# Two mixture-of-experts stages of a hybrid block: experts stacked on the partitions and merged with the layer norm ahead of them

## The edit

One function now runs the norm and the expert stage. VectorE runs the steps of group 0's gating after the norm's multiplies of chunks 9 to 27, and TensorE its logits between the norm's matmuls. The normed tokens are written to DRAM group by group and read back, chunk by chunk, as `rep`: the 32 channels of one image, copied to all four quarters of the partitions. Four experts stand on the four quarters, so that one image's 8 experts are two sides of 448 columns. VectorE multiplies both sides in one instruction of 896 columns, 4 for a chunk. The expert matmuls become 8 of 128 rows by 32 output columns for each chunk, each group of four writing the four quarters of one bank; the bias matmuls become 12 of 32 output columns. The split of the gates into three bf16 parts moves from VectorE to ScalarE (casts) and GpSimd (subtractions), the copy of a group's N for the logits is gone, and the loops are unrolled. The body of `gating` between its first and last lines is as before.

```diff
-FFN_COLS = dict(router=EQ, router_b=EQ, order=EQ, select=E_EXP * P, expert=E_EXP * P, expert_b=P, ident=P)
+STACK = P // C
+SIDES = E_EXP // STACK
+FFN_COLS = dict(router=EQ, router_b=EQ, order=EQ, select=E_EXP * P, expert=SIDES * C, expert_b=P, ident=P)
...
+def phase_ln_ffn(nc, name, X, N, PS, ln_const, const, tokens_d):
...
+    CHUNKS = G * NCH
+    REPS = 3
+    ACC_BANK, TURN_BANK, LOGIT_BANK = 4, 6, 7
+    DEPTH, VAR_BANK, VARS = 4, 4, 3
+    GATING_AT = NCH + 2
...
-        NG = ph.sb("NG", [P, T])
+        rep = ph.sb("rep", [P, REPS, QUAD, CH])
...
-        xe = ph.sb("xe", [P, XES, CH])
+        xe = ph.sb("xe", [P, 2, QUAD, SIDES, CH])
...
+            sp.dma_start(ln_cst[:, :], ln_const).then_inc(ln_loaded, 16)
             sp.dma_start(cst[:, :], const).then_inc(const_loaded, 16)
+
+            def spill(g):
+                sp.wait_ge(normed, NCH * (g + 1))
+                sp.dma_start(tokens_d[QUAD * g:QUAD * (g + 1)].rearrange("q c t -> (q c) t"), N[:, g, :]).then_inc(spilled, 16)
+
+            spill(0)
+            for k in range(CHUNKS):
+                g, c = divmod(k, NCH)
+                if k == REPS:
+                    for later in range(1, G):
+                        spill(later)
+                    sp.wait_ge(spilled, 16 * G)
+                if k == 0:
+                    sp.wait_ge(spilled, 16)
+                if k >= REPS:
+                    sp.wait_ge(gated, (k - REPS + 1) * QUAD)
+                src = tokens_d[QUAD * g:QUAD * (g + 1), :, c * CH:(c + 1) * CH].rearrange("q c t -> c q t")
+                for e in range(STACK):
+                    sp.dma_start(rep[C * e:C * e + C, k % REPS], src).then_inc(rep_loaded[k % REPS], 16)
 
         @block.tensor
         def _(pe):
             def logits(g, half):
-                pe.wait_ge(group_copied, g + 1)
+                if 2 * g + half > 0:
+                    pe.wait_ge(logits_moved, 2 * g + half)
                 for j in range(half * HB, half * HB + HB):
-                    mm = pe.matmul(PS[0:TT_TOK, j // HB, (j % HB) * EQ:(j % HB + 1) * EQ],
-                                   NG[:, j * TT_TOK:(j + 1) * TT_TOK], cst[:, at["router"]], start=True, stop=True)
+                    mm = pe.matmul(PS[0:TT_TOK, LOGIT_BANK, (j % HB) * EQ:(j % HB + 1) * EQ],
+                                   N[:, g, j * TT_TOK:(j + 1) * TT_TOK], cst[:, at["router"]], start=True, stop=True)
                 mm.then_inc(logits_ready, 1)
...
+            def spread_gates(k, q):
+                c, unit = k % NCH, k * QUAD + q
+                if q == 0:
+                    pe.wait_ge(gate_t_ready, k + 1)
+                if unit >= 2:
+                    pe.wait_ge(gated, unit - 1)
+                for side in range(SIDES):
+                    m = q * SIDES + side
+                    mm = pe.matmul(PS[:, 2 * (unit % 2) + side, 0:CH], sel16[0:3 * EQ, m * P:(m + 1) * P], gate_t[:, c * CH:(c + 1) * CH],
+                                   start=True, stop=True)
+                mm.then_inc(spread, 1)
+
+            def biases(k):
+                c = k % NCH
+                if k >= 2:
+                    pe.wait_ge(chunk_added, k - 1)
+                for a in range(3):
+                    for q in range(QUAD):
+                        side = slice(C * q, C * q + C)
+                        pe.matmul(PS[side, ACC_BANK + k % 2, 0:CH], eb_part[:, a, side], gate_t[:, c * CH:(c + 1) * CH], start=a == 0, stop=False)
+
+            def mix(k, side):
+                if side == 0:
+                    pe.wait_ge(gated, (k + 1) * QUAD)
+                for q in range(QUAD):
+                    mm = pe.matmul(PS[C * q:C * q + C, ACC_BANK + k % 2, 0:CH], cst[:, at["expert"]][:, C * side:C * side + C],
+                                   xe[:, k % 2, q, side, :], start=False, stop=side == SIDES - 1)
+                if side == SIDES - 1:
+                    mm.then_inc(mixed, 1)
...
+            for n in range(CHUNKS):
+                if n + 2 < CHUNKS:
+                    centre_chunk(n + 2)
+                if n + 1 < CHUNKS:
+                    var_chunk(n + 1)
+                if n == GATING_AT - 1:
+                    pe.wait_ge(const_loaded, 16)
+                    pe.wait_ge(normed, NCH)
+                    logits(0, 0)
+                if n == GATING_AT + 1:
+                    logits(0, 1)
...
+            pe.wait_ge(normed, CHUNKS)
+            turn(0, 0)
+            for q in range(QUAD):
+                spread_gates(0, q)
+            for k in range(CHUNKS):
+                g, c = divmod(k, NCH)
+                if g + 1 < G and c < 2:
+                    logits(g + 1, c)
+                for n in (2 * c + 1, 2 * c + 2):
+                    if n < NCH:
+                        turn(g, n)
+                if k + 1 < CHUNKS:
+                    if c == NCH - 1:
+                        turn(g + 1, 0)
+                    spread_gates(k + 1, 0)
+                    spread_gates(k + 1, 1)
+                biases(k)
+                mix(k, 0)
+                if k + 1 < CHUNKS:
+                    spread_gates(k + 1, 2)
+                mix(k, 1)
+                if k + 1 < CHUNKS:
+                    spread_gates(k + 1, 3)
...
+            def split(g):
+                act.wait_ge(gates_done, g + 1)
+                if g > 0:
+                    act.wait_ge(turned, g * NCH)
+                act.activation(parts[0], gates, ACT.Copy).then_inc(high_ready, 1)
+                act.wait_ge(rest_ready, 2 * g + 1)
+                act.activation(parts[1], rest, ACT.Copy).then_inc(high_ready, 1)
+                act.wait_ge(rest_ready, 2 * g + 2)
+                act.activation(parts[2], rest, ACT.Copy).then_inc(gates_ready, 1)
...
+                if n == GATING_AT + 14:
+                    exp_ratio(0)
+            split(0)
+            for g in range(G):
+                for c in range(NCH):
+                    act.wait_ge(turned, g * NCH + c + 1)
+                    act.activation(gate_t[:, c * CH:(c + 1) * CH], PS16[0:3 * EQ, TURN_BANK, 0:CH], ACT.Copy).then_inc(gate_t_ready, 1)
+                if g + 1 < G:
                     exp_ratio(g + 1)
-
-            exp_ratio(0)
-            with act.Fori(0, G - 1) as g:
-                group(g, True)
-            group(G - 1, False)
+                    split(g + 1)
...
+        @block.gpsimd
+        def _(pool):
+            for g in range(G):
+                pool.wait_ge(high_ready, 2 * g + 1)
+                pool.tensor_tensor(rest, gates, parts[0], ALU.subtract).then_inc(rest_ready, 1)
+                pool.wait_ge(high_ready, 2 * g + 2)
+                pool.tensor_tensor(rest, rest, parts[1], ALU.subtract).then_inc(rest_ready, 1)
...
-                link(dve.tensor_tensor(tmp[:, :, :], pick[0][:, :, :], pick[1][:, :, :], ALU.add))
-                yield
...
-                split = Link(dve, split_step, g * 4)
...
-                split(dve.tensor_copy(parts[0], gates))
-                yield
-                split(dve.tensor_tensor(rest, gates, parts[0], ALU.subtract))
-                yield
-                split(dve.tensor_copy(parts[1], rest))
-                yield
-                split(dve.tensor_tensor(rest, rest, parts[1], ALU.subtract))
-                yield
-                dve.tensor_copy(parts[2], rest).then_inc(gates_ready, 1)
...
+                dve.tensor_tensor(tmp[:, :, :], pick[0][:, :, :], pick[1][:, :, :], ALU.add).then_inc(gates_done, 1)
+
+            def add_chunk(k):
+                g, c = divmod(k, NCH)
+                dve.wait_ge(mixed, k + 1)
+                xc = X[:, g, c * CH:(c + 1) * CH]
+                dve.tensor_tensor(xc, xc, PS[:, ACC_BANK + k % 2, 0:CH], ALU.add).then_inc(chunk_added, 1)
+
+            ahead = gating(0)
+            for n in range(CHUNKS):
+                g, c = divmod(n, NCH)
+                dve.wait_ge(rstd_ready, n + 1)
+                dve.tensor_tensor(N[:, g, c * CH:(c + 1) * CH], PS[:, n % DEPTH, 0:CH], rstd[:, n % DEPTH, :], ALU.mult).then_inc(normed, 1)
+                if n >= GATING_AT:
+                    next(ahead, None)
+            assert next(ahead, None) is None
+            for k in range(CHUNKS):
+                g, c = divmod(k, NCH)
+                if c == 0:
+                    ahead = gating(g + 1) if g + 1 < G else iter(())
+                dve.wait_ge(rep_loaded[k % REPS], 16 * STACK * (k // REPS + 1))
+                if k >= 2:
+                    dve.wait_ge(mixed, k - 1)
+                for q in range(QUAD):
+                    unit = k * QUAD + q
+                    dve.wait_ge(spread, unit + 1)
+                    bank = 2 * (unit % 2)
+                    dve.tensor_tensor(xe[:, k % 2, q], rep[:, k % REPS, q:q + 1, :].to_broadcast([P, SIDES, CH]), PS[:, bank:bank + SIDES, 0:CH],
                                       ALU.mult).then_inc(gated, 1)
-                    if more and n == COPY_AT:
-                        copy_group(g + 1)
```

(158 more changed lines are left out.)

## The computation

```python
def _L2_ffn_ref(x, router_w, router_b, expert_w, expert_b):
    router_probs = jax.nn.softmax(x @ router_w + router_b, axis=-1)
    top_p, top_i = jax.lax.top_k(router_probs, K)
    top_p = top_p / jnp.sum(top_p, axis=-1, keepdims=True)
    expert_out = jnp.einsum('bnd,edc->bnec', x, expert_w) + expert_b
    gathered = jnp.take_along_axis(expert_out, top_i[..., None], axis=2)
    return jnp.einsum('bnk,bnkc->bnc', top_p, gathered)
...
t = t + _L2_ffn_ref(_ln_t(t), ...)     # _ln_t: layer norm over the 32 channels
t = t + _L3_attn_ref(_ln_t(t), ...)
t = t + _L3_ffn_ref(_ln_t(t), ...)
```

## Where the time went without the edit

| | |
|---|---|
| time, median of 3 runs | 5964.98 us (5963.15 to 5969.47) |
| the profiled execution's own time | 5962.43 us |
| its span | 5960.3 us |
| mean granted TensorE clock | 0.929 of full speed |
| TensorE matmul busy | 5075.2 us (85%) |
| VectorE busy | 4407.7 us (74%) |
| ScalarE busy | 2928.9 us (49%) |
| GpSimd busy | 313.1 us (5%) |
| DMA queue q1 | 158.13 MB, 10.4% of 16 engines' span |

### Its profile

How to read it: one execution, slowest core, us unless ns; L and a number is a source line. 1 busy time by engine, 2 the same in 40 slices (tenths; PEclk the granted TensorE clock), 3 DMA queues, 4 the chain that set the end, 5 groups by cost and what they waited for, 6 DMA issues and landing times. The chain is left out here.

```text
span 5960.3 us, 106877 instructions
## 1 busy us (share of the span) xinstructions
PE 5075.2 (85%) x43065; PEld 2316.2 (39%) x43065; DVE 4407.7 (74%) x7274; ACT 2928.9 (49%) x4592; POOL 313.1 (5%) x146
## 2 busy tenths in 40 slices
PE   4767766864999999999999976997999999997698
PEld 2444435631232333332333313443444444443344
DVE  7897775455887888887888814766888888886577
ACT  1323334540476666666666663024666666664300
POOL 0232210000000000000000001001000000001000
PEclk7887888986799999999999997998999999998799
DMA  1000000026000000000000001002111111113101
GB/s 51 2 2 2 2 2 24 22 66 178 1 12 23 20 15 15 14 15 28 15 15 15 15 23 45 0 23 71 28 40 37 37 29 40 34 28 78 39 0 44
DMA packets 59036, 171.08 MB, mean 29 GB/s; under 512 B 33024, under 2 KB 37120, under 8 KB 51968
## 3 DMA queue, kind: packets, MB, share of 16 engines
q1 hardware_dynamic: 57680, 158.13, 10.4%
q10 hardware_dynamic: 912, 6.69, 0.5%
HBM read 97.00 MB, written 67.57 MB: 28 GB/s over the span
## 5 line engine op out<-in xcount | busy, mean ns | idle before, releaser
L950 DVE TENSOR_REDUCE attn_block_max<-PS 128x1 f32<-128x448 f32 x2800 | 1549.3, 618 | 323.5 <-PE PS L852 319.2
L936 ACT ACTIVATE attn_probs<-PS,attn_sigma 128x896 f32<-128x896 f32 (+1 forms) x1456 | 1347.3, 975 | 633.8 <-PE PS L883 633.7
L852 PE MATMUL PS<-attn_keys,attn_queries 96*128 96x448 f16 x2800 | 1011.0, 368 | 74.7 <-DMA attn_queries<-queries_d 61.2
L883 PE MATMUL PS<-attn_queries,attn_keys 98*128 98x448 f16 x2800 | 952.6, 355 | 27.9 <-ACT attn_probs L936 24.1
L897 PE MATMUL PS<-attn_probs,attn_values 128*32 128x448 f32 x5600 | 750.4, 552 | 2.3 <-ACT attn_probs L936 2.3
L852 PEld LDWEIGHTS PS<-attn_keys,attn_queries 96*128 96x128 f16 x2800 | 272.9, 97 | 907.6 <-DVE attn_block_max L950 710.8
L2326 DVE TENSOR_TENSOR mamba_mix<-mamba_ex,mamba_gs 128x896 f32<-128x896 f32 x448 | 486.5, 1086 | 18.8 <-DVE mamba_xs L2305 11.0
L2109 ACT ACTIVATE mamba_ex<-PS 128x448 f32<-128x448 f32 x896 | 438.0, 540 | 113.4 <-PE PS L1960 112.4
L396 PE MATMUL PS<-ffn_xe,ffn_const 128*128 128x448 f32 x896 | 419.7, 552 | 20.9 <-DVE ffn_xe L533 19.8
L883 PEld LDWEIGHTS PS<-attn_queries,attn_keys 98*128 98x128 f16 x2800 | 260.0, 98 | 260.8 <-ACT attn_probs L936 128.5
L533 DVE TENSOR_TENSOR ffn_xe<-N,PS 128x448 f32<-128x448 f32 x448 | 266.7, 619 | 101.4 <-PE PS L387 79.2
(11 more groups left out here) (293 smaller groups left out, 7230.0 us busy)
## 6 DMA issues: line engine op xcount, KB each, us to landing
mamba_taps<-tokens_d SPq DMA_DIRECT2D x64, 392.0 KB, 6.9
out_d<-mamba_out SPq DMA_DIRECT2D x32, 392.0 KB
mamba_add_val<-out_d SPq DMA_DIRECT2D x16, 784.0 KB, 34.8
attn_keys<-keys_d SPq DMA_DIRECT2D x16, 588.0 KB, 5.2
attn_queries<-queries_d SPq DMA_DIRECT2D x16, 588.0 KB, 7.0
sums_d<-attn_result SPq DMA_DIRECT2D x16, 404.2 KB
values_d<-prep_vt SPq DMA_DIRECT2D x16, 400.0 KB, 4.3
attn_values<-values_d SPq DMA_DIRECT2D x16, 400.0 KB, 7.4
```

What stands on the lines that cost most here:

```text
L852: pe.matmul(ring_bank(n)[:, 0:CH], queries[u][0:PARTS, n // NCH * P:(n // NCH + 1) * P], keys[u][0:PARTS, n % NCH * CH:(n % NCH + 1) * CH] ...
L883: mm = pe.matmul(PS[:, 2 * ((s + u) % 2) + k % 2, 0:CH], keys[u][:, k * P:(k + 1) * P], queries[u][:, s // PAIRS * CH:(s // PAIRS + 1) * C ...
L936: act.activation(probs[:, (c + u) % 2, p % 4, 0:n, :], PS[:, bank:bank + n, 0:CH], ACT.Exp, scale=sigma[:, 0:1]).then_inc(probs_ready, 1)
L950: dve.tensor_reduce(block_max[:, n // NCH, n % NCH:n % NCH + 1], ring_bank(n)[:, 0:CH], AX.X, ALU.max).then_inc(ring_used, 1)
```

## Measured

Run time went down by 2.7%.

| | before | after |
|---|---|---|
| time, median | 5964.06 us | 5803.75 us |
| lowest and highest run | 5962.51 to 5969.47 | 5802.45 to 5813.88 |
| ratio of the times, 95% interval | | 0.9733 (0.9716 to 0.975) |
| span of the profiled execution | 5960.3 us | 5801.2 us |
| TensorE matmul busy | 5075.2 us | 4889.6 us |

The same measures of the second expert stage, with its norm ahead of it: the first row from the norm's first multiply to its last, the second from VectorE's first expert multiply to its last add (us; then PE, PEld, DVE, ACT and POOL busy, granted clock, DMA share, GB/s). They answer to the earlier trace rows.

A forecast was written before the change was run, and what follows sets the result against it. TensorE was taken to bound the expert stage before, VectorE after. The terms summed to 235 us a stage against 320, 85 less, 170 for two stages, giving 5800 us, between 5745 and 5872; faster with chance 0.95.

The forecast's parts named there:

- TensorE bounds the chunks before, and tiles of 32 columns free it: Expert stage: TensorE, busy 262.79 of 276 us at clock 0.99, bounds it before; the change cuts that work.
- the fourfold overlap: Expert matmuls, 8 a chunk: taken to overlap fourfold like the attention's float32 matmuls with 32 output columns.
- TensorE would need about half of its time: Expert chunks: with overlapping expert matmuls, TensorE was to need about half of its time before.
- VectorE becomes the bound at 139 + 54 us: Expert chunks: VectorE bounds after, 139 us for 28 chunks' multiplies and adds plus 54 us for gating groups 1 to 3.
- the sum: One expert stage from the norm's end: all forecast terms together, 235 us against 320, 85 us less.
- 25 us of waits in a stage's chunks: Expert chunks: 25 us of waits from logits ahead of the spreads, the group boundaries and the tail.
- The norm grows by 8 us, and 9 us pass between norm and chunks: Norm: about 8 us longer by interleaved gating and logits; split, turn and first spreads before chunk 0 about 9 us.
- The reads hide behind VectorE: Expert chunks: new reads of 896 KB a chunk take 5 us against about 7 on VectorE, so should hide.
- The strongest way to a loss: Reads at the one-transfer rate: 15.8 us a chunk, over 440 us a stage, kernel about 6220 us; slower had chance 0.04.
- A lower granted clock as a smaller loss: Expert chunks: TensorE idling more might get a lower clock, making its latency show in each chunk; no size given.

## Looking back

### Why the prediction was right, and where its sum was off

**The main cause.** The kernel got 160 us faster chiefly because the expert matmuls now have 32 output columns each and four of them overlap, which freed TensorE in the expert chunks; the rest of the change without this gained 6 us. With only the expert and bias matmuls made 128 columns wide again, and everything else of the change kept, the kernel took 5956.2 us, where the kernel before took 5962.6 us in the same session and the changed one 5803.8 us: 152 of the 160 us were gone. In the expert chunks of the second stage the expert matmuls kept TensorE busy for 209.9 us before, 66.2 us after, and 185.8 us in that wide variant; the bias matmuls gained nothing (20.5, 27.1 and 24.0 us). Stage by stage, 52 of 81 us were gained in the chunks and 29 us in the norm and the gap behind it, from the merge.

**TensorE bounds the chunks before, and tiles of 32 columns free it: right.** TensorE was busy 263 of 276 us at granted clock 0.99. After, it is busy 174 of 223 us at 0.84. The forecast took the fourfold overlap from the attention, where 5600 records of 552 ns stood in 750 us of busy time, 0.134 us a record; 448 such records would come to 60 us, and they took 66.2 us. A block of 8 records took 0.96 us against 3.17 us wide, 3.3 times less, both at clock 1.00. The Trainium skill, "TensorEngine Tiling (Array Packing)", section "Theoretical Speedup", gives up to 4 times for a dimension of at most 32; the 3.3 of these rows agrees. That TensorE would need about half of its time was too low: 174 of 263 us is two thirds, partly at the lower clock, at which such a block took 1.71 us instead of 0.96.

**VectorE becomes the bound at 139 + 54 us: right, slightly too dear.** Its busy time in the chunks was 183 us against the 193 us of the sum. VectorE's instructions that follow each other without a wait overlap at their ends: four multiplies of 1.09 us took 4.20 us. The lighter stream matters too: VectorE was busy for 212 us in the chunks before, and that work with the 37 us of waits would make 249 us of chunks, an estimate, where 223 were measured. No run kept the old VectorE stream beside the narrow matmuls, so its share is not shown. The Trainium skill, "TensorEngine Tiling (Array Packing)", section "PSUM Bottleneck", says that after a fourfold speedup of TensorE the copy out of PSUM may become the bottleneck; VectorE, which reads the spread gates and the results out of PSUM, is that engine here, busy for 183 of 223 us.

**25 us of waits in a stage's chunks: too small, and the step that was mis-sized.** VectorE waited 37 us. I had allowed for the logits (7 us of TensorE for a group) and for the ends of the groups, but the logits cost more than their own time (two blocks of 2.85 us in a group at clock 1.00). Each half stands in one block ahead of spreads that VectorE needs. The second half stands behind the expert matmuls of a whole chunk, so that VectorE reaches it before TensorE has made it (waits of 6.2, 5.3 and 3.6 us). The one PSUM bank for both halves held nothing up: TensorE waited for VectorE ahead of no block of logits. The very first block ran at a granted clock of 0.50 and took 5.3 us. With 13 of 14 of these matmuls left out in groups 1 to 3 the kernel took 5756.6 us, 47 us less, and VectorE's waits in the second stage fell from 46.1 to 25.1 us, the 8.7 us ahead of the chunks among them. What is left in the chunks without the logits is 16 us. The granted clock rose from 0.84 to 0.88 in that variant, and what of the 47 us hangs on it was not told apart.

**The norm grows by 8 us, and 9 us pass between norm and chunks: right.** The norm's multiplies took 49.2 us instead of 40.5, and 8.7 us passed until the first expert multiply, instead of 46 us. With the gating of group 0 moved back behind the norm, the kernel took 5843.7 us, 40 us more: this much the interleaving is worth in two stages. In that variant the gap was 38.7 us, 7.7 us less than before. This rest fits the barrier and the load of constants that no longer stand there: before, VectorE reached the copy of group 0 8.4 us after the norm's end (5604.3 to 5612.7 us). No run put them back alone.

**The reads hide behind VectorE: right.** 896 KB a chunk, 104 GB/s over the chunks, with the loads landing after a median of 4.5 us; no wait of VectorE in the second stage is put down to them. The strongest way to a loss, reads at the rate of one transfer alone, did not come about.

**The sum.** Measured for the second stage from the norm's last multiply of before: 321.5 us before (5604.3 to 5925.8 us); after, 8.7 us of longer norm, 8.7 us of head and 223.3 us of chunks, 240.7 us. The forecast was 235. So a stage gained 81 us, not 85. Against the sum, 12 us of waits and 3 us of other pauses of VectorE were missing, and 10 us of VectorE work stood in it that did not come. The close total owes something to that luck: 5800 us was forecast, 5803.75 us measured.

**The gains don't add up piece by piece.** Overlap of the gating was worth 40 us with the narrow matmuls, and the narrow matmuls 152 us with everything else in place. In the wide variant norm and gap kept their gain of 29 us a stage, yet the chunks took 301 us, 26 us more than the 275 us of before. The new order keeps spreads waiting behind blocks of four wide matmuls: VectorE stood still 2.1 and 2.3 us for spreads behind two such blocks of 3.17 us. That this is all of the 26 us is not shown, as the granted clock was lower too, 0.92 instead of 0.99.

**A lower granted clock as a smaller loss: it came, and no term of the sum held it.** The clock in the chunks fell from 0.99 to 0.84, and TensorE's latency showed: the first block of logits took 5.30 us at clock 0.50, with a wait of 6.46 us for the spreads behind it; the same block one group later took 2.85 us at 1.00, with a wait of 2.79 us. What the lower clock costs in the whole stage was not measured.

### What to carry to other kernels

When a block-diagonal matmul bounds a stage, consider restacking its operand so that each small block contracts over all 128 partitions and writes its own 32 output columns. Here four then ran side by side, and it paid even at the price of a trip of the operand through DRAM, since the reads hid behind VectorE. Once the bound moves to another engine, look for blocks of work on the old one that stand ahead of what the new one needs: the logits cost VectorE about 21 us of waits in a stage here, though TensorE had idle time to spare over the stage as a whole. Count what an interleaving saves by how much the gap shrinks, less what the stage that takes the work up grows by: here the gap went from 38.7 to 8.7 us and the norm grew by 8.7 us, about 20 us a stage.

### What the runs showed of the hardware

TensorE's granted clock was low in its pauses and for a while behind them: 1.00 in the norm, 0.52 in a gap of 40 us in which it was busy for 12.33 us (the variant with the gating behind the norm), 0.50 between 5550 and 5560 us in the changed kernel, where it was busy for 9.37 of 10 us, behind a pause of 10.24 us that ended at 5543.33 us, and 1.00 in the last group of the wide variant. The two levels are 1.2 and 2.4 GHz. In the chunks TensorE was busy 78% of the time at a mean of 0.84, where it had been 95% at 0.99.

The same instructions stand in the traces at both levels. A block of 28 logit records took 5.30 us at 0.50 and 2.85 us at 1.00, and four narrow expert matmuls (8 records) 1.71 us and 0.96 us.
